# The scan stage's output step: the add to the residual rows on GpSimd, normalised rows in SBUF, three tasks in earlier slots

### Which function is being tuned?

```python
# x: [8, 256, 512]; _layernorm over the last axis, eps 1e-5
x = x + _layernorm(_L0_attn_ref(_layernorm(x), ...))      # gated MLP with the smallest half dropped
x = x + _layernorm(_L0_ffn_ref(_layernorm(x), ...))       # router
x = x + _layernorm(_L1_attn_ref(_layernorm(x), ...))      # the scan stage
x = x + _layernorm(_L1_ffn_ref(_layernorm(x), ...))       # gated LoRA

def _L1_attn_ref(hidden_states, ...):
    x, z = split(hidden_states @ in_proj_w)                # 2 x 1024 channels
    xc = silu(causal_conv4(x) + conv_b)
    dt_r, Bm, Cm = rmsnorm of the three parts of xc @ x_proj_w.T
    dt = softplus(dt_r @ dt_proj_w.T + dt_bias)
    # for each channel d, state n:  h = exp(dt * A[d, n]) * h + dt * Bm[n] * xc ;  y = sum_n h * Cm[n]
    y = (ys + D_param * xc) * silu(z)
    return y @ out_proj_w.T
```

### What was edited?

`out_apply` moves from VectorE to GpSimd. ScalarE writes the normalised rows to SBUF in place of the PSUM bank: tile 0 to `x_in[:, 0]`, tile 1 to the second pair of `padded`. TensorE may begin the next output tile once ScalarE has scaled the one before. In the plan, `out_apply` of tile 0 goes from slot 8 to 9, `out_scale` and `out_apply` of tile 1 from 29 and 30 to 28 and 29, the store from 31 to 30, and TensorE's `ssm_mean` from slot 23 to 22 (ScalarE keeps its part of it in slot 24).

```diff
-        8: [("x_first", 1), ("out_apply", 0)], 9: [("dt", 4), ("x", 1), ("y", 1)],
+        8: [("x_first", 1)], 9: [("dt", 4), ("x", 1), ("y", 1), ("out_apply", 0)],
...
-        21: [("dt", 7), ("ssm_first", 0), ("ssm", 0), ("y", 4)], 22: [("out_part", 5)],
-        23: [("ssm_mean", 0), ("out_part", 6)], 24: [("out", 1)],
+        21: [("dt", 7), ("ssm_first", 0), ("ssm", 0), ("y", 4)], 22: [("out_part", 5), ("ssm_mean", 0)],
+        23: [("out_part", 6)], 24: [("out", 1)],
...
-        28: [("z_first", 2)], 29: [("dt", 9), ("z", 2), ("y", 6), ("out_scale", 1)],
-        30: [("z_first", 3), ("z", 3), ("out_apply", 1)], 31: [("out_store", 0)],
+        28: [("z_first", 2), ("out_scale", 1)], 29: [("dt", 9), ("z", 2), ("y", 6), ("out_apply", 1)],
+        30: [("z_first", 3), ("z", 3), ("out_store", 0)], 
...
-    BEHIND = {"act": {"turn": 1, "x": 1, "z": 1, "conv": 1, "ssm": 2, "ssm_mean": 1, "dt": 1},
+    BEHIND = {"act": {"turn": 1, "x": 1, "z": 1, "conv": 1, "ssm": 2, "ssm_mean": 2, "dt": 1},
...
+    def normed(k):
+
+        return x_in[:, 0, :] if k == 0 else padded[:, 1, :, K - 1:]
+
+    def shaped(k, rows):
+        return rows if k == 0 else rows.rearrange("p (k l) -> p k l", k=2)
...
+        def out_apply(t, k):
+            b, _ = t
+            pool.wait_ge(out_normed, b * TC + k + 1)
+            if k == 0:
+                pool.wait_ge(res_loaded, b * 16 + 16)
+            pool.sem_inc(pace, 1)
+            rows = shaped(k, x_res[:, k, :])
+            X.tensor_tensor(rows, normed(k), rows, ALU.add).then_inc(x_ready, 1)
...
-            normed = out_bank(b, k)[:, 0:H]
...
-            A.activation(normed, normed, ACT.Identity, bias=out_shift[:], scale=out_rstd[:])\
+            A.activation(normed(k), shaped(k, out_bank(b, k)[:, 0:H]), ACT.Identity, bias=out_shift[:], scale=out_rstd[:])\
...
             after(V.bn_stats(stat6[:], out_bank(b, k)[:, 0:H]))
+            wait(dve, out_normed, b * TC + k)
+            dve.sem_inc(pace, 1)
             after(V.bn_aggr(out_mean_var[:], stat6[:]))
...
-        def out_apply(t, k):
-            b, _ = t
-            dve.wait_ge(out_normed, b * TC + k + 1)
-            dve.sem_inc(pace, 1)
-            normed = out_bank(b, k)[:, 0:H]
-            if k == 0:
-                dve.wait_ge(res_loaded, b * 16 + 16)
-            after(V.tensor_tensor(x_res[:, k, :], normed, x_res[:, k, :], ALU.add))
-            dve.sem_inc(out_read, 1)
-            dve.sem_inc(x_ready, 1)
...
-                wait(pe, out_read, b * TC + k)
+                wait(pe, out_normed, b * TC + k)
```

More of the change, by code:

```diff
@@ L906, in selective_scan @@
     y_skip, y_ready = sem("y_skip"), sem("y_ready")
-    out_done, out_read, y_used = sem("out_done"), sem("out_read"), sem("y_used")
+    out_done, y_used = sem("out_done"), sem("y_used")
     stats_out, scales_out, out_normed = sem("stats_out"), sem("scales_out"), sem("out_normed")
@@ L1142, in gate_y @@
                 .then_inc(y_ready, 1)
+        def out_apply(t, k):
[6 more added lines that the diff above has]
+            X.tensor_tensor(rows, normed(k), rows, ALU.add).then_inc(x_ready, 1)
         return Batches("pool", pool, main, {
-            "norm_apply": spread_taps, "dt": make_dt, "y": gate_y})
+            "out_apply": out_apply, "norm_apply": spread_taps, "dt": make_dt, "y": gate_y})
     def scalar(act):
@@ L1339, in out @@
             after(V.bn_stats(stat6[:], out_bank(b, k)[:, 0:H]))
+            wait(dve, out_normed, b * TC + k)
+            dve.sem_inc(pace, 1)
             after(V.bn_aggr(out_mean_var[:], stat6[:]))
             dve.sem_inc(stats_out, 1)
-        def out_apply(t, k):
-            b, _ = t
-            dve.wait_ge(out_normed, b * TC + k + 1)
-            dve.sem_inc(pace, 1)
-            normed = out_bank(b, k)[:, 0:H]
-            if k == 0:
-                dve.wait_ge(res_loaded, b * 16 + 16)
-            after(V.tensor_tensor(x_res[:, k, :], normed, x_res[:, k, :], ALU.add))
-            dve.sem_inc(out_read, 1)
-            dve.sem_inc(x_ready, 1)
         return Batches("dve", dve, main, {
             "norm": norm, "ssm_apply": ssm_apply,
-            "y": skip_y, "out": out, "out_apply": out_apply, "end": restart})
+            "y": skip_y, "out": out, "end": restart})
     def tensor(pe):
```

### What does the profiler show before the change?

One profiled execution on the slowest core, in us unless ns is written; L12 is line 12 of the kernel. 1 busy time (PEld: TensorE's weight loads), 2 busy tenths in 40 slices (PEclk: granted clock), 3 DMA queues, 4 the chain that ended last, 5 costly groups with the idle time before them and its releaser, 6 DMA issues. The chain is left out here.

```text
span 1797.9 us, 21465 instructions
## 1 busy us (share of the span) xinstructions
PE 1648.6 (92%) x6226; PEld 1099.8 (61%) x6226; DVE 1477.6 (82%) x2181; ACT 987.2 (55%) x2090; POOL 875.0 (49%) x668
## 2 busy tenths in 40 slices
PE   7999999999998879999999999999999999675886
PEld 3445444444546468777777777777687777442742
DVE  4778888778874389999999899999899998994545
ACT  3234334333434288787776786886786886551300
POOL 1111211121130187877677777777776777771111
PEclk9999999999999899999999999999999999998898
DMA  8001000000010310300301102103003003002201
GB/s 318 24 13 35 19 19 22 31 18 18 24 35 6 107 65 1 118 1 2 129 1 69 63 1 95 36 1 126 6 1 130 1 1 118 1 1 91 76 30 65
DMA packets 40005, 85.96 MB, mean 48 GB/s; under 512 B 8336, under 2 KB 9616, under 8 KB 39888
## 3 DMA queue, kind: packets, MB, share of 16 engines
q1 hardware_dynamic: 39888, 84.60, 13.5%
HBM read 71.75 MB, written 12.85 MB: 47 GB/s over the span
## 5 line engine op out<-in xcount | busy, mean ns | idle before, releaser
L1106 POOL TENSOR_TENSOR c_state<-c_dtx,c_B_all 128x1024 f32<-128x1024 f32 x256 | 599.4, 2358 | 91.5 <-PE c_y L1371 90.3
L1302 DVE TENSOR_TENSOR_SCAN c_decay<-c_decay,c_state 128x1024 f32<-128x1024 f32 x256 | 586.3, 2290 | 25.7 <-ACT c_decay L1169 11.2
L1371 PE MATMUL c_y<-c_state,c_ident 128*128 128x256 f32 x2048 | 491.4, 384 | 43.0 <-DVE c_state L1304 42.7
L1169 ACT ACTIVATE c_decay<-c_dt,c_A_neg 128x256 f32<-128x256 f32 x1024 | 426.3, 463 | 163.9 <-DVE c_state L1304 147.8
L1371 PEld LDWEIGHTS c_y<-c_state,c_ident 128*128 128x128 f32 x2048 | 386.9, 191 | 129.7 <-DVE c_state L1304 48.7
L1304 DVE TENSOR_TENSOR c_state<-c_decay,c_C_all 128x1024 f32<-128x1024 f32 x256 | 313.4, 1224 | 8.8
L1403 PE MATMUL c_front<-c_xnT,c_in_proj 128*128 128x256 f32 x992 | 239.0, 387 | 17.1 <-ACT c_xc L1232 15.9
L1403 PEld LDWEIGHTS c_front<-c_xnT,c_in_proj 128*128 128x128 f32 x992 | 184.3, 191 | 61.9 <-ACT c_xc L1232 21.1
L690 PE MATMUL a_down_bank<-a_w_down,a_actT 128*128 128x512 f32 x352 | 161.4, 608 | 4.5 <-ACT a_actT L601 4.5
L648 PE MATMUL a_mm<-a_w_gate,a_xnT 128*128 128x512 f32 (+1 forms) x384 | 153.3, 556 | 2.7 <-ACT a_xnT L548 1.4
L648 PE MATMUL a_mm<-a_w_up,a_xnT 128*128 128x512 f32 (+1 forms) x384 | 155.1, 554 | 0.0
(11 more groups left out here) (252 smaller groups left out, 1830.0 us busy)
## 6 DMA issues: line engine op xcount, KB each, us to landing
c_B_all<-bc_rows SPq DMA_DIRECT2D x32, 512.0 KB, 8.1
c_C_all<-bc_rows SPq DMA_DIRECT2D x32, 512.0 KB, 9.0
a_x_in<-x SPq DMA_DIRECT2D x16, 256.0 KB, 2.7
c_in_proj<-in_proj SPq DMA_DIRECT2D x2, 2048.0 KB, 15.5
a_x_res<-x SPq DMA_DIRECT2D x16, 256.0 KB, 2.7
x_after_router<-a_x_out SPq DMA_DIRECT2D x16, 256.0 KB, 2.1
c_x_in<-x_after_router SPq DMA_DIRECT2D x8, 512.0 KB, 4.1
c_x_res<-x_after_router SPq DMA_DIRECT2D x8, 512.0 KB, 3.8
```

The costliest lines, as they stand in the source:

```text
L1106: X.tensor_tensor(state[:, g, :].rearrange("p (n l) -> p n l", n=GN), a, B_all[:, parity, g * GN:(g + 1) * GN, :], ALU.mult).then_inc(inpu ...
L1169: last = A.activation(decay[g % 2][:, n, :], dt[:, j % 2, :], ACT.Exp, scale=A_neg[:, j, g * GN + n:g * GN + n + 1])
L1302: V.tensor_tensor_scan(hidden, hidden, state[:, g, :], 0.0, ALU.mult, ALU.add).then_inc(scanned, 1)
L1371: last = T_.matmul(y_bank[j % 2][:, 0:L], ident[:], state[:, g, n * L:(n + 1) * L], start=(g == 0 and n == 0), stop=(g == G - 1 and n == G ...
```

### How fast was the old version?

| | |
|---|---|
| median of 3 runs | 1802.76 us (1799.3 to 1803.26) |
| the profiled execution's own time, and its span | 1799.67 us, 1797.9 us |
| busy over the span | TensorE 92%, VectorE 82%, ScalarE 55%, GpSimd 49% |
| busy in the 440 us from 940 to 1380 us (scan stage) | TensorE 428.7, VectorE 410.4, ScalarE 328.9, GpSimd 321.7 us |
| granted TensorE clock in that stretch | 1.00 |
| last batch's output ends, last stage begins | about 1651 and 1654 us |

### Did it help?

Run time stayed within half a per cent, down by 0.43%.

The changed kernel takes 1794.05 us (median of 9 runs, 1790.93 to 1797.58) against 1802.76 us before (9 runs); the ratio is 0.9957, 95% interval 0.9947 to 0.9967. That is 8.7 us less, where 22 was forecast; the time lies 0.05 us outside the range.

What follows compares the result with a forecast made beforehand. The prediction took VectorE's queue to set the pace, TensorE following with little room. Of 12.0 + 5.6 = 17.6 us in the stretch, 40 us over the stage, it took 22 us, forecasting 1781 us, range 1769 to 1794.

Steps and rivals of the forecast that it cites:

- What leaves VectorE: Scan stage, 940 to 1380 us: add and its waits 12.0 us, row wait 5.6; together 17.6, or 40 us over 256 slots.
- What of it stays: Over the scan stage, a little over half of the 40 us, 22 us, as TensorE's work is unchanged with 11.3 us idle.
- The earlier mean task: Before the B, C and dt rows: `ssm_mean` one task sooner comes about 2 us earlier, covering VectorE's 1.4 us wait each time.
- The batch change: Around it VectorE already waits 7.1 us for ScalarE's decays, which will take back part of what tile 1 gains.
- The estimate for an add of 512 columns: On GpSimd, two adds a batch: 1.3 us each, from 730 ns for 256 columns, held by its idle time.
- The forecast's way to 1820 us: GpSimd's queue stands for ScalarE's scaling, delaying the scan's inputs: 2 us in each of 16 tiles; chance of slower 0.04.
- The last add: Before the last stage, the only add lying open on GpSimd: 0.6 us longer than on VectorE.

### Why the prediction missed, and what it had right

**What leaves VectorE: right.** The forecast was that the add, its waits and the wait before the B, C and dt rows leave VectorE's queue, 17.6 us in 440 us and 40 us over the stage. In the fourth of the eight batches the add of tile 0, the wait before the rows and the add of tile 1 gave 1.86, 1.51 and 2.28 us, 5.65 in all, where 40 us in eight batches is 5.0.

**What of it stays: the step that failed.** The forecast held that VectorE's queue sets the pace of the slots and TensorE follows with little room. It is the other way round: TensorE paces, and what VectorE gained it mostly lost again waiting. The forecast named the bound ("its idle time in the stretch is 11.3 us ... of it 7.5 are waits for ScalarE's convolution rows, which stay") and then took "a little over half: 22 us" of the 40. By its own two numbers TensorE had 11.3 - 7.5 = 3.8 us to give in that stretch, and 3.8 x 256 / 111 = 8.8 us over the stage. The kernel gained 8.7. The half had no working behind it; it lay between two engines' sums where the smaller one is the ceiling. The agreement to a tenth is luck, though: the waits for the convolution rows did not quite stay (7.5 to 4.9 us), and TensorE's idle time fell by 2.5, from 11.3 to 8.8 us.

**The main cause** of the small gain is that TensorE works through its queue in order and almost without a gap, busy 98% of the 440 us in the middle of the stage, so that VectorE can't run further ahead of it. With a quarter of the state sums left out on TensorE the kernel before gained 26 us in the stage and the changed one 30. Of the 17.6 us that the forecast counted, 11.1 were waits of VectorE, for the scaling (5.5) and before the B, C and dt rows (5.6). With those sums left out, the kernel before had only 1.9 and none of them: they were TensorE's lateness seen from VectorE, and could not be won on VectorE. In the changed kernel they came back under other names: statistics that wait for TensorE's product (5.3 us in 440, new), and decays (16.4 us, from 7.1). Of the growth in the decay waits, 4.0 us stand in slot 31, where ScalarE had first stood 1.7 us for a projection and then did the scaling that the change had moved one slot earlier; these go when TensorE has less work, but what the earlier slot costs was not measured alone. Another 2.9 us stand in slots 2 to 4, the batch change, and 2.1 in slots 13 and 17.

**The earlier mean task: forecast at 1.4 us a batch before the bound, measured zero.** With TensorE's mean for the B, C and dt rows one slot earlier as the only change, the kernel took 1803.04 us against 1802.22 (ratio 1.0002); with that mean alone put back, the changed kernel took 1794.26 us against 1794.05. It took a 1.4 us wait away, and 1.3 us stood two slots later before TensorE's last output product. Putting a task sooner in a queue that hardly idled only changed the order here.

**The batch change: direction right.** The forecast said ScalarE's decays would take back a part of what tile 1 gains; from the third batch on, slots 1 to 6 lost 1.1 to 1.4 us in each. With the silu of z left out in both kernels their distance in the stage grew from 8.1 to 11.1 us. So this is a minor share of what was given back.

**GpSimd: right.** The estimate for an add of 512 columns was 1.3 us; it takes 1.26. No wait of VectorE for it is listed, and with a quarter of the state sums left out the third, fifth and seventh batches were 3.0 to 4.0 us shorter with both adds on GpSimd than with them on VectorE. The forecast's way to 1820 us did not occur. The last add, alone in the open, was put at 0.6 us longer, and the add itself is (1.27 us for 0.69); the part behind the last scan grew by 0.5 us, in one execution each and at other clocks, so that this agreement shows little.

The Trainium skill, "Perfetto Trace Analysis", section Identifying the Most-Contended Engine, advises to improve the engine with the highest occupancy first. The same section holds that matmul busy share is a poor measure of how close TensorE is to its roofline, and has its headroom judged by the share of peak FLOPs or by weight-load busy. In the changed kernel weight loads had 333 of 440 us (76%), VectorE 410 (93%) and matmuls 431 (98%). By weight loads VectorE would be the most contended engine; by matmuls it is TensorE. Here the measurement decides for the latter: the queue had 8.8 us left, and taking work out of it paid 26 to 30 us.

The Trainium skill, "SBUF — State Buffer", section Who interferes with whom, says that a VectorE instruction with at most one SBUF input, outside the two-port modes, doesn't contend with GpSimd. The trace agrees: VectorE's scan takes 2,290 ns before and 2,292 after, and its multiply 1,224 in both, each with one input in PSUM; the scan at 1246.15 us, with GpSimd's add running beside it from 1247.02, took 2.30 us.

What stays open: why ScalarE shows 2 to 3 us of idle time at every second batch change, put down to "issue", in every kernel here. It falls together with the edge of the loop, whose body is two batches, but no run took it away. Nor did a run relieve TensorE and ScalarE together, so it is not shown that the two make up all that was given back.

### What carries over to other kernels?

Where two engines are nearly full, work out for each one how much idle time it has in the stage and which part of that the change can reach; the smallest of these is a ceiling for the gain, which is not a share of the largest. A wait that ends on an engine is worth removing only if no busier queue stands behind it, so look for the next place where the freed engine waits for the full one. If the wait shrinks when the full engine alone gets less work, it was that engine's. To find the bound, take a little work from one engine at a time, in the kernel before as well as after.

### What did the runs show of the hardware?

A wait named after ScalarE can be TensorE's: in slots 3, 13 and 31 of the changed kernel the late decays stand behind copies that had waited for a projection (1.17 us at 1255.23, 1.51 us at 1172.46, 1.70 us at 1242.32). ScalarE's scaling from PSUM to SBUF took 778 ns, a little more than the 752 from PSUM to PSUM. With the fourth states left out, the kernels without and with this change ran at mean granted clocks of 0.83 and 0.91 from 1490 to 1600 us, mostly the stage's last batch, with TensorE busy 77 and 69 of the 110 us. With the full work it was 0.98 in both, with TensorE busy 86 and 87 us.
